# Larger blocks for summing the weights, and another order of stores and loads

## The diff under test

The sums are taken in 48 blocks of 1 MB (128 x 2048 float32) through six buffers that lie in the room of `wgs` and `wus`, which hold nothing until step 14. VectorE and ScalarE take the blocks in turn, 3 or 4 a step, and GpSimd loads five ahead. The quantized units keep the four `p0in` buffers, whose first three loads are issued in step 13. SyncE issues the ternary stores of a step before the next load of x, not behind it. The second load of xT comes ahead of the second half of wv instead of behind it.

```diff
+def sum_block(W3, k):
+    w, m = W3[k // 16], k % 16
+    if k < 32:
+        return w[(m // 2) * 128:(m // 2 + 1) * 128, (m % 2) * 2048:(m % 2 + 1) * 2048]
+    return w[m * 256:(m + 1) * 256, :].rearrange("(two p) c -> p two c", two=2)
+
 def sums_at(i):
-    return range(min(7 * i, 96), min(7 * i + 7, 96)) if i >= 0 else range(0)
+    lo, hi = (min(max(k, 0), 14) * 48 // 14 for k in (i, i + 1))
+    return range(lo, hi)
...
+def sum_on_act(k):
+    return k % 2 == 1
...
-def on_act(n):
-    return n % 7 in (1, 3, 5) if n < 96 else n % 3 == 2
+def on_act(u):
+    return u % 3 == 2
...
+    NPS = 6
...
+        psum_in = [t.ap().bitcast(F32)[:, k * 2048:(k + 1) * 2048]
+                   for t in (wgs, wus) for k in range(4)][:NPS]
...
# sync
+                w8_stores(i)
                 if i + 2 < NC:
                     x_load(i + 2)
-                w8_stores(i)
...
# gpsimd
+            def sum_load(k):
+                if k >= 48:
+                    return
+                if k >= NPS:
+                    ws, wn = sum_done(k - NPS)
+                    e.wait_ge(ws, wn)
+                dst = psum_in[k % NPS]
+                eng.dma_start(out=dst if k < 32 else dst.rearrange("p (two c) -> p two c", two=2),
+                              in_=sum_block(W3, k)).then_inc(d_ps[k % NPS], 16)
...
             def pump(i):
-                for u in sums_at(i):
+                for k in sums_at(i):
+                    sum_load(k + NPS - 1)
+                if i == 13:
+                    for u in range(NP0 - 1):
+                        unit_load(u)
+                for u in quants_at(i):
                     unit_load(u + NP0 - 1)
-                for u in quants_at(i):
-                    unit_load(96 + u + NP0 - 1)
...
-            w_load(d_wv, wv_sb, wv_d)
+            w_load(d_wv, wv_sb, wv_d, (0,))
+            xT_load(1)
+            w_load(d_wv, wv_sb, wv_d, (1,))
             for i in range(-2, NC + 1):
-                if i == -2:
-                    xT_load(1)
-                elif i % 2 == 1 and (i + 3) // 2 < 16 and i > 0:
+                if i % 2 == 1 and (i + 3) // 2 < 16 and i > 0:
                     xT_load((i + 3) // 2)
                 if i == -2:
                     w_load(d_wo, wo_sb, wo_d)
-                    for n in range(NP0 - 1):
-                        unit_load(n)
+                    for k in range(NPS - 1):
+                        sum_load(k)
...
# vector
-            def unit_sum(u):
-                col = 32 * unit_of(u)[0] + (u // 16 * 8 + u % 8 if u < 64 else u - 64)
-                e.wait_ge(d_p0[u % NP0], 16 * (u // NP0 + 1))
-                eng.reduce_sum(p0acc[:, col:col + 1], p0in[u % NP0][:], axis=AX.X,
+            def unit_sum(k):
+                e.wait_ge(d_ps[k % NPS], 16 * (k // NPS + 1))
+                eng.reduce_sum(p0acc[:, k:k + 1], psum_in[k % NPS], axis=AX.X,
                                apply_absolute_value=True).then_inc(v_rs, 1)
```

More of the change, by code:

```diff
@@ L136, in build_program @@
         d_p0, d_w8 = sems("d_p0_", NP0), sems("d_w8_", 2)
+        d_ps = sems("d_ps", NPS)
         d_s1l = sems("d_s1l", 4)
@@ L190, in build_program @@
         p0w8 = [E1(nc.sbuf_tensor(f"p0w8_{i}", [128, D], FP8)) for i in range(2)]
-        p0acc = E1(nc.sbuf_tensor("p0acc", [128, 96], F32))
+        p0acc = E1(nc.sbuf_tensor("p0acc", [128, 48], F32))
         p0sum = E1(nc.sbuf_tensor("p0sum", [128, 3], F32))
@@ L234, in build_program, with sum_done, unit_done @@
         pd = [E2(nc.psum_tensor(f"pd{i}", [128, 512], F32)) for i in range(2)]
[L237 to L245, removed]
+        psum_in = [t.ap().bitcast(F32)[:, k * 2048:(k + 1) * 2048]
+                   for t in (wgs, wus) for k in range(4)][:NPS]
+        NSQ = sum(on_act(u) for u in range(96))
+        def sum_done(k):
+            return (s_rs if sum_on_act(k) else v_rs), k // 2 + 1
+        def unit_done(u):
+            return ((s_w8 if on_act(u) else v_w8),
+                    sum(on_act(u) == on_act(m) for m in range(u + 1)))
         def w8_out(u):
@@ L252, in w8_out @@
             return (wgs, wus)[wi][:, (ss * 8 + b) * D:(ss * 8 + b + 1) * D]
-        UNITS_OF_PIECE = [[unit_done(96 + 16 * (p // 2) + k) for k in (13, 14, 15)]
+        UNITS_OF_PIECE = [[unit_done(16 * (p // 2) + k) for k in (13, 14, 15)]
                           for p in range(8)]
@@ L271, in w8_stores @@
                     if u >= 64:
-                        ws, wn = unit_done(96 + u)
+                        ws, wn = unit_done(u)
                         e.wait_ge(ws, wn)
@@ L346, in gpsimd, with w_load @@
             e = Lane(eng)
-            def w_load(dw, sb, dr):
-                for r in range(2):
+            def w_load(dw, sb, dr, halves=(0, 1)):
+                for r in halves:
                     sl = slice(r * 512, (r + 1) * 512)
@@ L363, in xT_load, with unit_load @@
                                   "(ic p) t -> p ic t", p=128)).then_inc(d_xT[cp % 2], 16)
-            def unit_load(n):
-                if n >= 192:
+            def sum_load(k):
+                if k >= 48:
                     return
-                wi, b, ss = unit_of(n % 96)
-                if n >= NP0:
-                    ws, wn = unit_done(n - NP0)
+                if k >= NPS:
+                    ws, wn = sum_done(k - NPS)
                     e.wait_ge(ws, wn)
-                eng.dma_start(out=p0in[n % NP0][:],
+                dst = psum_in[k % NPS]
+                eng.dma_start(out=dst if k < 32 else dst.rearrange("p (two c) -> p two c", two=2),
+                              in_=sum_block(W3, k)).then_inc(d_ps[k % NPS], 16)
+            def unit_load(u):
+                if u >= 96:
+                    return
+                wi, b, ss = unit_of(u)
+                if u >= NP0:
+                    ws, wn = unit_done(u - NP0)
+                    e.wait_ge(ws, wn)
+                eng.dma_start(out=p0in[u % NP0][:],
                               in_=W3[wi][b * 128:(b + 1) * 128, ss * D:(ss + 1) * D]
-                              ).then_inc(d_p0[n % NP0], 16)
+                              ).then_inc(d_p0[u % NP0], 16)
             def pump(i):
-                for u in sums_at(i):
+                for k in sums_at(i):
[4 more added lines that the diff above has]
+                for u in quants_at(i):
                     unit_load(u + NP0 - 1)
-                for u in quants_at(i):
-                    unit_load(96 + u + NP0 - 1)
             def rsqrt(c):
@@ L671, in unit_q @@
                 wi = unit_of(u)[0]
-                n = 96 + u
-                k = unit_done(n)[1]
-                e.wait_ge(d_p0[n % NP0], 16 * (n // NP0 + 1))
+                k = unit_done(u)[1]
+                e.wait_ge(d_p0[u % NP0], 16 * (u // NP0 + 1))
                 e.wait_ge(v_sc, 5)
                 e.wait_ge(v_w8, k - 1)
-                eng.tensor_scalar(p0lo[:], p0in[n % NP0][:], thr[:, 3 + wi:4 + wi], None,
+                eng.tensor_scalar(p0lo[:], p0in[u % NP0][:], thr[:, 3 + wi:4 + wi], None,
                                   ALU.is_lt).then_inc(v_p1, 1)
@@ L681, in unit_q @@
                     e.wait_ge(d_w8[u % 2], 16 * ((u - 64) // 2))
-                eng.scalar_tensor_tensor(w8_out(u), p0in[n % NP0][:], thr[:, wi:wi + 1],
+                eng.scalar_tensor_tensor(w8_out(u), p0in[u % NP0][:], thr[:, wi:wi + 1],
                                          p0lo[:], ALU.is_gt, ALU.subtract, saturate=False
@@ L686, in pump @@
             def pump(i):
-                for u in sums_at(i):
+                for k in sums_at(i):
+                    if not sum_on_act(k):
+                        unit_sum(k)
+                for u in quants_at(i):
                     if not on_act(u):
-                        unit_sum(u)
-                for u in quants_at(i):
-                    if not on_act(96 + u):
                         unit_q(u)
             def scales_begin():
-                e.wait_ge(v_rs, 96 - NSS)
-                e.wait_ge(s_rs, NSS)
+                e.wait_ge(v_rs, 24)
+                e.wait_ge(s_rs, 24)
                 eng.reduce_sum(p0sum[:], p0acc.ap().rearrange("p (w n) -> p w n", w=3),
@@ L907, in scalar, with unit_sum @@
             e = Lane(eng)
[L909 to L913, removed]
+            def unit_sum(k):
+                e.wait_ge(d_ps[k % NPS], 16 * (k // NPS + 1))
+                eng.activation(psum_in[k % NPS], psum_in[k % NPS], AF.Abs, bias=CZERO, scale=1.0,
+                               accum_out=p0acc[:, k:k + 1]).then_inc(s_rs, 1)
             def unit_q(u):
                 wi = unit_of(u)[0]
-                n = 96 + u
-                e.wait_ge(d_p0[n % NP0], 16 * (n // NP0 + 1))
+                e.wait_ge(d_p0[u % NP0], 16 * (u // NP0 + 1))
                 e.wait_ge(v_sc, 5)
-                eng.activation(p0in[n % NP0][:], p0in[n % NP0][:], AF.Identity, bias=CMAGIC,
+                eng.activation(p0in[u % NP0][:], p0in[u % NP0][:], AF.Identity, bias=CMAGIC,
```

(8 more changed lines are left out.)

## What the kernel has to compute

```python
def step(carry, qkv):                       # over 4096 positions, 16 heads of 64
    S_K, C_QV, G = carry
    q_t, k_t, v_t = qkv
    G = G + k_t[..., :, None] * einsum('bhk,bhkv->bhv', k_t, C_QV)[..., None, :]
    S_K = S_K + k_t[..., :, None] * k_t[..., None, :]
    C_QV = C_QV + q_t[..., :, None] * v_t[..., None, :]
    S_C = einsum('bhkj,bhjv->bhkv', S_K, C_QV)
    return (S_K, C_QV, G), einsum('bhk,bhkv->bhv', q_t, S_C - G)

def _weight_quant(w):                       # w_gate, w_up, w_down: 4096 x 1024 elements each
    scale = 1.0 / clip(mean(abs(w)), 1e-05)
    return clip(round(w * scale), -1.0, 1.0) / scale

x = _layernorm(x + attention(x))            # x: 8 x 4096 x 1024, float32
x = _layernorm(x + bitlinear(silu(bitlinear(x, w_gate)) * bitlinear(x, w_up), w_down))
```

## Where the time went without the edit

| what | value |
|---|---|
| time, median of 3 runs | 2141.39 us (2135.78 to 2277.02) |
| profiled execution's own time | 2140.86 us |
| span of its slowest core | 2139.0 us (cores 2118.0 to 2139.0) |
| TensorE (PE) busy | 1988.1 us, 93% |
| VectorE (DVE) busy | 1095.2 us, 51% |
| ScalarE (ACT) busy | 813.5 us, 38% |
| PE busy from 100 to 400 us (sums) | 264.00 of 300 us |
| PE busy from 500 to 600 us (w_gate, w_up made ternary) | 97.85 of 100 us |
| PE busy from 700 to 800 us (w_down made ternary and stored) | 65.70 of 100 us |
| VectorE, sum of one unit (L667) | 1217 ns |

### Its profile

One profiled execution on the slowest core, in us unless ns is written; L12 is line 12 of the kernel. 1 busy time (PEld: TensorE's weight loads), 2 busy tenths in 40 slices (PEclk: granted clock), 3 DMA queues, 4 the chain that ended last, 5 costly groups with the idle time before them and its releaser, 6 DMA issues.

```text
span 2139.0 us, 39784 instructions; the slowest of 8 cores (2118.0 to 2139.0 us)
## 1 busy us (share of the span) xinstructions
PE 1988.1 (93%) x15330; PEld 1095.6 (51%) x15330; DVE 1095.2 (51%) x1635; ACT 813.5 (38%) x1071; POOL 176.8 (8%) x348
## 2 busy tenths in 40 slices
PE   4788898999997769999999999999999999999998
PEld 3566676677775534444444444444444444444443
DVE  0355555678875555445445444544544454454443
ACT  1355555577674443322232232223223232223321
POOL 2121221222221100000000000000000000000000
PEclk9999999999998879999999999999999999999999
DMA  9677776777875444232232122223223222322221
GB/s 141 159 213 231 218 219 215 200 215 201 228 226 159 170 135 150 43 71 55 49 75 55 45 59 67 53 50 74 55 50 59 70 45 50 74 55 50 64 46 49
DMA packets 245656, 237.62 MB, mean 111 GB/s; under 512 B 175200, under 2 KB 204000, under 8 KB 244960
## 3 DMA queue, kind: packets, MB, share of 16 engines
q0 software_dynamic: 52608, 117.45, 21.7%
q1 hardware_dynamic: 192864, 117.64, 21.0%
HBM read 172.13 MB, written 37.75 MB: 98 GB/s over the span
## 4 chain that ended last, share of the span: by engine, by line
PE 80%; DMA 11%; DVE 3%; issue 2%; ACT 2%; another core or an unknown queue 1%; POOL 0%; DVEq 0%; SPq 0%; POOLq 0%; ACTq 0%
PE pd L598 21%; PE pg L586 20%; PE pu L586 20%; PE pb L445 9%; PE pb L458 3%; DMA w_hbm<-p0w 2%; DMA p0in<-wd 2%; PE pb L559 2%; DMA p0in<-wu 2%; DMA wk_sb<-wk 2%; DMA p0in<-wg 2%; PE pb L492 1%; DMA s_hbm<-x_c 1%; PE pb L586 1%
## 5 line engine op out<-in xcount | busy, mean ns | idle before, releaser
L964 ACT ACTIVATE ht<-pg,cons,xsc 128x512 f32<-128x512 f32 x252 | 195.7, 777 | 790.9 <-PE pg L586 790.9
L586 PE MATMUL pg<-wgs,xqT 128*128 128x512 fp8e4 x2016 | 476.2, 379 | 3.6 <-ACT ht L964 2.0
L586 PE MATMUL pu<-wus,xqT 128*128 128x512 fp8e4 x2016 | 476.2, 379 | 0.0
L765 DVE SCALAR_TENSOR_TENSOR ht<-pu,xsc,ht 128x512 f32<-128x512 f32 x252 | 189.1, 751 | 546.4 <-PE pu L586 546.3
L598 PE MATMUL pd<-wds,hqT 128*128 128x512 fp8e4 x2048 | 447.1, 379 | 0.0
L598 PEld LDWEIGHTS pd<-wds,hqT 128*128 128x128 bf16 x2048 | 200.4, 98 | 241.6
L586 PEld LDWEIGHTS pg<-wgs,xqT 128*128 128x128 bf16 x2016 | 197.1, 98 | 242.0 <-issue 4.8
L586 PEld LDWEIGHTS pu<-wus,xqT 128*128 128x128 bf16 x2016 | 197.3, 98 | 237.9
L445 PE MATMUL pb<-xTb,wq_sb 128*128 128x128 bf16 x2048 | 146.9, 243 | 93.2 <-DVE x_c L721 62.8
L971 ACT ACTIVATE ht<-ht,cons,hsc 128x1024 f32<-128x1024 f32 x128 | 148.4, 1230 | 130.7 <-DVE hsc L784 130.7
L445 PEld LDWEIGHTS pb<-xTb,wq_sb 128*128 128x128 bf16 x2048 | 142.0, 111 | 97.3 <-issue 96.4
(11 more groups left out here) (94 smaller groups left out, 1645.4 us busy)
## 6 DMA issues: line engine op xcount, KB each, us to landing
p0in<-wg POOLq DMA_DIRECT2D x64, 512.0 KB, 7.0
p0in<-wu POOLq DMA_DIRECT2D x64, 512.0 KB, 6.5
p0in<-wd POOLq DMA_DIRECT2D x64, 512.0 KB, 6.1
x_c<-x SPq DMA_DIRECT2D x32, 512.0 KB, 6.7
s_hbm<-x_c SPq DMA_DIRECT2D x32, 512.0 KB, 5.1
s1x<-s_hbm SPq DMA_DIRECT2D x32, 512.0 KB, 3.2
y<-r2t SPq DMA_DIRECT2D x32, 512.0 KB, 3.0
xTb<-xT POOLq DMA_DIRECT2D x16, 512.0 KB, 11.5
```

Source lines behind the costliest of these rows:

```text
L586: mm = eng.matmul(ps[:], xqT[c % 2][:, ic * 128:(ic + 1) * 128], ws[:, co:co + 512], start=(ic == 0), stop=(ic == 7))
L765: eng.scalar_tensor_tensor(hsl, up[:], xsc[:, 2 * (c % 4) + 1:2 * (c % 4) + 2], hsl, ALU.mult, ALU.mult).then_inc(v_h, 1)
L964: eng.activation(ht[c % 2][:, p * 512:(p + 1) * 512], gate[:], AF.Silu, bias=CZERO, scale=xsc[:, 2 * (c % 4):2 * (c % 4) + 1]).then_inc(s_ ...
```

## Timing with the edit

Change in run time: -2.5%.

The changed kernel takes 2085.12 us (median; 2138.59 us for the kernel before beside it). The ratio is 0.9751, with a 95% interval of 0.9712 to 0.9789: 53 us less. In some executions the cores of one die have a lower clock; the ratios leave these out, and where a profile shows it, only the other die is read.

What follows compares the result with a forecast made beforehand. The prediction held two attention stretches bound by the weights, not TensorE: the sums and the steps with ternary stores. Sums 38 plus stores 20 less start 5 made 53 us off 2141, so 2088 us, range 2064 to 2118.

Steps and rivals of the forecast that it cites:

- What held the sums: Steps with sums: VectorE waits for weights, too few asked for ahead; 23.4 to 20.5 us a step, 38 us over 13.
- the waiting that was kept in reserve: Steps with sums: 270 GB/s should fit at 19.6 us a step, but with some waiting left 20.5 us was taken.
- The transfers had the room: Sums: DMA engines not full, share 0.72 at 226 GB/s; 270 GB/s would be a share of 0.86.
- The forecast's 5.3 MB a step: Sums: bytes moved in a step, from 23.4 us at 226 GB/s; at 19.6 us that is 270 GB/s.
- The way to no gain: Sums: eight cores saturate the transfers, steps stay near 23 us, about 2121 us; no own chance, within 2% had 0.25.
- Three transfers on their way: Sums before the change: three 512 KB transfers on their way while VectorE stands in its queue waiting for the next.
- the set-off: Start: ScalarE's first block costs about 5 us and takes back what the earlier second xT load gives.
- the sum's term: Start: 5 us of cost, taken off the gain in the sum.
- The stores: Steps with ternary stores: s1 wait and stretched first store leave the path, 4 us a step, 20 us over five.
- The feed-forward phase only moved forward: Feed-forward phase behind attention: TensorE's own, only moves forward; no gain or loss counted.

## Looking back

### Why the prediction was right, and which of its terms were off

The main cause of the gain is the room for weights that are asked for ahead during the sums, 6 MB of buffers instead of 2 MB. It took the 13 steps with sums from 296.6 to 255.4 us in the mean of the cores. That it is the room and not the 1 MB blocks is shown by two runs: units of 512 KB through twelve buffers in 6 MB gave a ratio of 0.9728 to the kernel before, blocks of 1 MB through two buffers in 2 MB gave 1.0025; the change itself gave 0.9751. The second cause is the order of ternary stores and x loads: alone in the kernel before it gave 0.9916, and without it the change gave 0.9832. How much of the 6 MB is needed stays open: from 108 to 320 us on the slowest core the change had 2.0 MB under way in the mean, never more than four of the six blocks, and the other buffers held blocks that had landed or waited to be loaded again.

- **What held the sums was seen rightly, but its term was too small.** The prediction read that VectorE stood in its queue waiting for weights and so kept TensorE's banks, because few loads were asked for ahead. It took 20.5 us for a step after the change, with some waiting left, and 38 us for 13 steps. The steps came to 19.6 us in the mean, and no wait of VectorE for the weights of the sums is left: 120.0 us of it before on the slowest core, none after. The 13 steps saved 47.5 us on that core (305.1 to 257.6) and 41.2 us in the mean. TensorE's waits ahead of a projection of q, for the residual add behind VectorE's sums, fell there from 31.4 us to 0.2 us. The missed step is the waiting that was kept in reserve; there was none.
- **The transfers had the room that was read from their share.** The forecast was a share of 0.86 at 270 GB/s; from 200 to 300 us the changed kernel shows 0.90 at 263 GB/s, and TensorE 99% busy; over all of the sums (108 to 366 us) it is 0.82 at 236 GB/s. The forecast's 5.3 MB a step came from a stretch at 226 GB/s, where all of the sums of the kernel before moved 215 GB/s. The way to no gain, saturated transfers that hold the steps near 23 us, didn't come.
- **Three transfers on their way was a fair count.** The code loads three units ahead of the one in use, so while an engine waits for a unit up to four can be under way. In the trace, while VectorE waited for weights (slowest core), four were under way in 26% of the time, three in 48%, 2.9 in the mean, which is 1.4 MB. With two blocks of 1 MB it was 1.6 MB, and that kernel's steps took 24.7 us, not the 27 us that I expected of it from 1 MB; TensorE's waits there came mostly through ScalarE (30.5 us of waiting for its copy of kT, 13.5 us for the residual add).
- **The start lost what was forecast, and the set-off was wrong.** The prediction put about 5 us on ScalarE's first block, one more MB behind wo, said that this takes back what the earlier load of xT gives, and still took 5 us off the sum. The first normalisation comes 5.7 us later in the mean (108.7 against 103.0; 107.5 in the run with only the order of stores put back, whose start is the same), so the sum's term held, and no gain of the earlier load shows: with 512 KB units, the same order of loads and 6 MB of room, the first normalisation comes at 103.6 us. The price hangs on the size of a block and on how many are asked for with it: with 1 MB blocks through two buffers it comes at 105.2 us on cores 0 to 3, where the kernel before has 103.1 us and the change 108.2 us. On core 0 TensorE waits 8.0 us for wv, whose second half now comes behind xT, where the kernel before has no such wait; the run with 512 KB units has 10.2 us of it and starts almost as early as the kernel before, so that wait isn't the price.
- **The stores: 20 us forecast, 20.2 us measured, by the mechanism named, but shared out otherwise.** The prediction took the wait for the store of s1 (3.30 us) and the stretch of the first ternary store (7.55 against 4.81 us) off the path, less 2 us, 4 us a step in five steps. Four steps went from 110.5 to 90.3 us, 5 us each. The fifth gained 2.6 us, and the sixth and last with such stores lost 2.7 us, so that 20 us came out is partly luck. With only the order put back the four steps took 110.9 us, and VectorE's wait for a free buffer on core 0 rose from 13.7 to 35.9 us. In step 26 on the slowest core the two ternary stores on the chain of waits take 2.10 and 5.90 us, where the store of s1 and the two took 15.7 us: 7.7 us less, of which the step keeps 5.3 us (31.3 to 26.0 us). So the first store went from 7.55 to 2.10 us, further than the 4.81 us that the forecast had for it, and the second grew from 4.81 to 5.90 us.
- **The feed-forward phase only moved forward:** 1395.9 us before, 1396.2 us after, the last steps of the loop included. The 11 steps between sums and stores are 7.5 us longer on the slowest core and 6.3 us shorter on core 0, 0.8 us shorter in the mean; in the mean nothing was given back there.

The terms by the stretches are 41.2 + 20.2 - 5.7 = 55.7 us in the mean of the cores, against 38 + 20 - 5 = 53 us; the time came to 2085.12 us where 2088 was forecast. That it came so close is partly luck: on the slowest core, which sets the time, the sums gave 9.5 us more than their term, and the 11 steps behind them took 7.5 us back, for which the forecast had no term.

### What to carry to other kernels

When an engine in program order waits for loads while the transfers aren't full, add up the bytes that may be asked for ahead, and look for room that is idle in that stage (here the resident weights' own, before they exist). Cut that room into small pieces rather than large ones, as the first piece then lands sooner; here that was 5.1 us at the start (103.6 against 108.7 us), too little to show in the whole time (0.9728 and 0.9751, with overlapping intervals). A queue that waits for a store to land before it may issue a load should issue first whatever doesn't depend on that store, if the load has steps to spare.

### What wasn't expected of the hardware

**Transfers of 512 KB did as well as transfers of 1 MB once enough were under way**, with 19.6 us a step for both. At the start the larger block, with four more asked for behind it, cost time. ScalarE's first sum on core 0, from the timeline, with the idle time before it in brackets: the changed kernel, then the one with 512 KB units in 6 MB.

```profile
86.16 2.00 ACT L941 ACTIVATE wgs<-wgs,cons 128x2048 f32<-128x2048 f32 x1 [13.01 <-DMA wgs<-wg]
```

```profile
81.88 1.15 ACT L941 ACTIVATE wgs<-wgs,cons 128x1024 f32<-128x1024 f32 x1 [9.32 <-DMA wgs<-wg]
```

It begins 4.3 us earlier with the small unit, and the operation is 0.85 us shorter.

**A wait of TensorE cost more than its length.** The 64 matmuls of a projection took 6.42 us in step 8 before the change, right behind a wait of 3.55 us. The table of windows of the kernel before over this projection and the next one, of k, which follows without a wait (the last three columns are the granted clock, the share of the transfers and GB/s):

```profile
263.20:269.70 6.50, 6.48 (x70) 6.40 (x72) 4.27 (x8) 0.59 (x1) 1.41 (x3) 0.56 0.77 239
270.20:273.90 3.70, 3.70 (x68) 3.70 (x68) 3.70 (x6) 1.84 (x4) 0.00 (x0) 1.00 0.65 146
```

Behind the wait the granted clock is 0.56, mostly the 1.2 GHz level; in the next projection it is 1.00, the 2.4 GHz level. After the change the same projection of step 8 takes 3.68 us with no wait ahead of it, 2.74 us less. Six of the thirteen projections of q over the sums were so long, 5.4 to 6.4 us. All of the sums on the slowest core, before and after:

```profile
105.00:410.00 305.00, 267.22 (x3747) 202.15 (x3745) 167.32 (x239) 171.32 (x286) 63.42 (x121) 0.93 0.73 215
```

```profile
108.00:366.00 258.00, 251.78 (x3756) 187.46 (x3754) 157.57 (x211) 173.09 (x255) 42.58 (x75) 1.00 0.82 236
```

Of the 47.0 us between the two, TensorE stood idle 31.6 us less, and it was busy 15.4 us less with nearly the same instructions, at 1.00 instead of 0.93; 13.1 us of that are the projections of q (61.8 to 48.7 us). So about a third of the gain of the sums is the slow clock behind the waits. The Trainium skill, TensorE: Matmul & The Clock Gate, section Part 1, says that a gate grants the full or half the rate by how busy the array has been lately; this case's trace agrees, with 0.56 behind the wait and 1.00 after it. The prediction took whole step times from rows, so this part was in its terms without being named.
